# A decoder kernel whose layer norms get their log table from a small Ln in place of table loads written by hand

**Trace summary.** The page is one execution under the profiler, slowest core; times in us unless marked ns, Lnnn a source line. Parts: engine busy times, 40 slices in busy tenths (PEclk is TensorE's granted clock), DMA queues, the critical chain, the costliest instruction groups (busy, mean ns, idle before and its releaser), DMA issues. The chain is left out here.

```text
span 2600.5 us, 33345 instructions
## 1 busy us (share of the span) xinstructions
PE 2009.7 (77%) x12139; PEld 1248.1 (48%) x12139; DVE 1849.6 (71%) x2540; ACT 1213.2 (47%) x2059; POOL 927.4 (36%) x548
## 2 busy tenths in 40 slices
PE   2888774116499999999947799988994775799996
PEld 1457552002376666666634567763542332344442
DVE  4249884986777888888844465554543998999976
ACT  0013231544476766766722233323443883566654
POOL 1014443213146777777735222223101000443430
PEclk8988776658699999999979899998997998899998
DMA  3224655002438999999961000003325330000001
GB/s 145 65 97 168 247 186 227 16 0 82 148 122 270 261 276 268 260 278 265 254 176 57 1 1 1 1 1 129 97 82 196 129 120 0 1 1 1 1 1 65
DMA packets 119668, 305.39 MB, mean 117 GB/s; under 512 B 29521, under 2 KB 49489, under 8 KB 115922
## 3 DMA queue, kind: packets, MB, share of 16 engines
q1 hardware_dynamic: 98450, 252.44, 26.5%
q0 software_dynamic: 21056, 50.84, 10.3%
HBM read 215.54 MB, written 88.77 MB: 117 GB/s over the span
## 5 line engine op out<-in xcount | busy, mean ns | idle before, releaser
L1332 PE MATMUL x_group<-x_xt,x_gu 128*128 128x256 f16 x2640 | 361.5, 275 | 34.5 <-DVE x_part L1443 29.3
L1443 DVE SCALAR_TENSOR_TENSOR x_part<-x_group,x_scale,x_part 128x256 f32<-128x256 f32 x660 | 286.4, 474 | 95.3 <-ACT x_part L1385 86.8
L1298 POOL TENSOR_TENSOR x_part<-x_part 128x512 f32<-128x512 f32 x165 | 236.1, 1431 | 176.9 <-DVE x_part L1443 176.1
L1332 PEld LDWEIGHTS x_group<-x_xt,x_gu 128*128 128x128 fp8e4 x2640 | 229.5, 98 | 141.2 <-issue 60.0
L1385 ACT ACTIVATE x_part<-x_group,x_scale 128x256 f32<-128x256 f32 x660 | 265.1, 473 | 11.6 <-PE x_group L1332 11.4
L2444 POOL TENSOR_TENSOR f_part<-f_part 128x1024 f32<-128x1024 f32 x44 | 120.4, 2737 | 188.1 <-DVE f_part L2471 188.1
L157 PE MATMUL mean_n<-residual,const_tables 128*128 128x512 f32 x160 | 78.7, 647 | 137.8 <-PEq L764 101.6
L1779 POOL TENSOR_TENSOR c_pt<-c_pt,const_tables 128x1024 f32<-128x1024 f32 x32 | 75.8, 2370 | 259.8 <-ACT c_pt L1753 259.8
L2342 PE MATMUL f_group<-f_x_hi,f_raw 128*128 128x512 f16 x352 | 138.8, 394 | 32.0 <-DVE f_part L2471 24.5
L1289 POOL DMA_INDIRECT mixed_rows<-x_y,moe_rows x94 | 150.1, 1597 | 33.3 <-issue 19.9
L1349 PE MATMUL x_y_ps<-x_d_hi,x_h_hi 128*128 128x512 f32 x330 | 157.7, 478 | 2.5 <-ACT x_y L1407 1.8
(11 more groups left out here) (326 smaller groups left out, 4876.4 us busy)
## 6 DMA issues: line engine op xcount, KB each, us to landing
x_d_hi<-down_hi SPq DMA_DIRECT2D x50, 768.0 KB
x_d_lo<-down_lo SPq DMA_DIRECT2D x50, 768.0 KB
x_gu<-codes_gu SPq DMA_DIRECT2D x50, 384.0 KB, 7.2
p_w<-d_s SPq DMA_DIRECT2D x17, 768.0 KB, 7.6
down_hi<-p_hi SPq DMA_DIRECT2D x17, 768.0 KB, 4.5
down_lo<-p_lo SPq DMA_DIRECT2D x17, 768.0 KB, 6.3
aux<-ct SPq DMA_DIRECT2D x2, 4096.0 KB, 13.6
cross_values<-y_v_out SPq DMA_DIRECT2D x16, 512.0 KB, 2.8
```

The lines of the kernel that those rows point to most:

```text
L1298: pool.tensor_tensor(x[:, 0, :, :], x[:, 0, :, :], x[:, 1, :, :], ALU.add).then_inc(summed, 1)
L1332: mm = pe.matmul(group_ps[s % 2][:, q, :], codes[:, q, col:col + P], xt[u][:, k, q, :], start=k == 0, stop=k == 1)
L1443: dve.scalar_tensor_tensor(x, group_ps[s % 2][:, 2 + q, :], scale[v][:, o, 2 + q:3 + q], x, ALU.mult, ALU.add).then_inc(ev_dve, 1)
```

**Timings so far.**

- median of 3 runs: 2602.77 us (2596.96 to 2603.3)
- the profiled execution's own time: 2602.77 us
- span of the profiled execution: 2600.5 us
- TensorE matmul busy: 2009.7 us, 77%
- VectorE busy: 1849.6 us, 71%
- ScalarE busy: 1213.2 us, 47%
- GpSimd busy: 927.4 us, 36%
- table loads at L232, the layer norms: 6, 1283 ns each
- table loads at L807 and L811, the recurrence: 8 and 8, 1283 ns each
- table loads at L1989 and L2544: 1 and 1, 1283 ns each

**Computes.**

```python
def _layernorm(x, axis=-1, eps=1e-05):
    m = jnp.mean(x, axis=axis, keepdims=True)
    v = jnp.var(x, axis=axis, keepdims=True)
    return (x - m) / jnp.sqrt(v + eps)

# _L0_xattn_ref (WKV recurrence), each step
y_t = (e1 * aa + e2 * vt) / (e1 * bb + e2)

# _L1_xattn_ref: q and k, heads of 16
def _rmsnorm(t):
    return t * jax.lax.rsqrt(jnp.mean(t * t, axis=-1, keepdims=True) + EPS)

# _L1_ffn_ref, its end
rms = jnp.sqrt(jnp.mean(y * y, axis=-1, keepdims=True) + EPS)
return y / rms

x = _layernorm(x + _L0_attn_ref(x, ...))
x = _layernorm(x + _L0_xattn_ref(8, 256, 512, ..., x, ctx_2048))
x = _layernorm(x + _L0_ffn_ref(x, ...))
x = _layernorm(x + _L1_attn_ref(x, ...))
x = _layernorm(x + _L1_xattn_ref(x, ctx_2048, ...))
x = _layernorm(x + _L1_ffn_ref(x, ...))
```

**Patch.** Four loads of a named table set (one for Ln and Exp in the layer norm, in the norms of q and k and in the RMS norm, one for Ln in the recurrence) are taken out. What table a function needs is then left to the compiler's automatic loads. In the layer norm each of the 4 tiles gets an Ln of a 128 x 1 column ahead of its waits.

```diff
--- before.py
+++ after.py
@@ -22,8 +22,6 @@
 TT = 512
 NT = T // TT
 LN_EPS = 1e-5
-LOG = "natural_log"
-LOG_EXP = "natural_log_exp_and_others"
@@ -141,6 +139,7 @@
         halved = prepare_next is None
         base_pairs, ahead = g.pairs, 2 if halved else 1
         g.pairs += NT if halved else 0
+        primed = sb("primed", [P, 1])
         eps = g.const("eps")[:, 0:1]
@@ -229,10 +228,10 @@
                     act.wait_ge(var_ready, base + t - 1)
                 act.activation(squares[t % 2][:, :, :], centred[t][:, :, :], ACT.Square).then_inc(squares_ready, 1)
 
-            act.preload_act_table_set(LOG_EXP)
             square(0)
             square(1)
             for t in range(NT):
+                act.activation(primed[:, :], eps, ACT.Ln)
                 act.wait_ge(var_ready, base + t + 1)
                 if t >= 2:
                     act.wait_ge(normed, base + t - 1)
@@ -804,7 +803,6 @@
             def invert(n):
                 x = e[n % RING_E][:, :, :]
-                act.preload_act_table_set(LOG)
                 act.wait_ge(den_ready, n + 1)
                 act.activation(x, x, ACT.Ln).then_inc(logged, 1)
                 act.wait_ge(logged, n + 1)
```

**Effect.** The kernel now needs 0.88% more time.

The kernel after the change takes 2625.26 us (median of 4 runs, 2624.11 to 2626.89), against 2603.03 us for the kernel before in the same comparison (2596.96 to 2605.19): a ratio of 1.0088, 95% interval 1.0074 to 1.0102, 22 us slower.

A forecast was written before the change was run, and what follows sets the result against it. Stages run tile after tile, with ScalarE making each factor between TensorE's sum and VectorE's scaling. Halved norms 16, other layer norms 10, RMS norm 3, q and k 6, recurrence 0 sum to 35 us: 2637 us, range 2606 to 2652 us.

The forecast's parts named there:

- The automatic loads would give Ln one set and Exp another, so that the sets alternate: Where the change acts: Ln gets an Ln-only set, Exp its own; a layer-norm tile gains 2.8 us, small Ln included.
- The other end: Rival for all changed stages: Ln automatically gets the joint set, nothing alternates, about 2600 us; chance of within 0.3%: 0.16.
- An automatic load stands ahead of its function's wait and hides in idle time: On ScalarE: a 1283 ns load precedes its function's wait, so it costs only what idle time doesn't hide.
- Four us for a halved norm, four of them: Four halved layer norms: after idle time before Ln and queued VectorE scalings, an estimated 4 us remains each, 16 us in all.
- Five us for each of the two norms that aren't halved: Two other layer norms: Ln starts right behind its square, so 5 us on each, 10 us in all.
- The recurrence, nothing: Recurrence: keeps two loads in each piece, the first now automatic but still ahead of the wait; no added time.
- Three us for the RMS norm and six for q and k: RMS norm: ScalarE's cycle passes VectorE's, 3 us; q and k: Ln load hidden, Exp loads add 10.3 us, 6 counted.
- The sum of 35 us: Whole kernel: the predicted added time over layer norms, RMS norm, q and k, and recurrence, giving 2637 us.

**Why the prediction was right in its mechanism and too large in its sum.**

Here a "halved" norm is one of the four layer norms in which VectorE adds pairs of squares before TensorE sums them; the cross projection is the stage with the norms of q and k.

The main cause: without a load of the joint Ln and Exp set written by hand, the automatic loads bring a set for Ln that lacks Exp and then another for Exp, so that each Ln and Exp pair costs two loads of 1283 ns. Made to alternate in the six layer norms alone, the kernel before grew by 12.5 us (ratio 1.0049, 1.0035 to 1.0063); made to alternate for q and k and in the RMS norm alone, it grew by 10.1 us (1.0039, 1.0025 to 1.0052); the sum, 22.6 us, agrees with the 22.2 us of the change. With the joint set put back at the head of the layer norms, and the small Ln left in, the changed kernel took 2601.64 us, which is the time before.

- **The automatic loads would give Ln one set and Exp another, so that the sets alternate.** Right: 24 loads ahead of Ln and 24 ahead of Exp in the layer norms, 8 and 8 for q and k, 4 and 4 in the RMS norm. The Trainium skill's page "ScalarE: Activation LUTs", section "Table sets: the hidden batching unit", says that Ln and then Exp cost one load since a joint set has both. The runs agree where that set is loaded by hand (none of these loads remains in the norms); left to itself the choice was the alternation here.
- **The other end: the automatic load brings the joint set, about 2600 us.** It didn't come by itself. Loaded by hand in the layer norms, and kept behind them for all but the RMS norm, it gave 2601.64 us, no change, as forecast for this end.
- **An automatic load stands ahead of its function's wait and hides in idle time.** Right for the load ahead of Ln for q and k: Ln's wait for TensorE shrank from 25.2 to 17.7 us, and each of the eight Ln still waited 0.78 us or more behind its load. With a load added ahead of Ln alone in the layer norms, the kernel took 2602.99 us against 2603.11 us.
- **Four us for a halved norm, four of them.** Right for three: 25.7 us became 29.7 us. The reason is ScalarE's order and not the length of one chain. With one load a tile ahead of Exp a halved norm grew by 1.3 us, with one ahead of Ln by nothing, with both by 3.6 us, and the small Ln makes it 4.0 us (29.35 us without it, 29.73 us with it). Both together leave ScalarE no idle time: a tile took it 5.84 us. The size came out right in part by luck. I took it from 2.00 us of idle time ahead of one Ln and from 6.69 us of queued scalings; what absorbed the 10.7 us of new work were 6.10 us of idle time ahead of all four Ln and only 0.67 us by which the last factor had been early. The fourth halved norm decodes weights on VectorE between its tiles, and these filled part of the wait: 1.5 us.
- **Five us for each of the two norms that aren't halved.** This is the step that failed: they cost 0.3 us and 2.9 us, 3.2 us in place of 10. I read the slack ahead of Ln, which was nothing, since Ln started right behind the square. But the square itself had waited 4.40 us for the centred tile, whose mean comes behind another tile's variance sum on TensorE. Two loads and a small Ln made the Exp ahead of this square end 2.3 us later, and the square's wait took that up: it fell to 2.08 us, and the square started 13.78 us after the first centring in both kernels. So the cost of norm 3 lies at its end, where VectorE waited 1.83 us and 1.74 us for the last two factors, in place of 0.42 us. In norm 2 VectorE's last scaling took 5.91 us before, beside a GpSimd multiply that took 6.54 us; after the change the multiply ended 2 us earlier in the norm, and the last two scalings took 7.27 us. So it seems that VectorE waited for the factor in time that it had lost beside GpSimd before. With one load a tile ahead of Exp, norm 2 grew by 1.7 us, more than with both, and there the multiply took 6.54 us again. This is read from the traces and no run isolated it.
- **The recurrence, nothing.** Right: 96.38 us and 96.39 us, and still 96.39 us with all its 16 loads gone. VectorE sets its pace: before the change it was busy for 95.95 us of the 96.38 us.
- **Three us for the RMS norm and six for q and k.** The lengths grew by 2.3 us and 6.5 us, of which 1.3 us came back with the load at the stage's head. For q and k the Exp load lies on the way from variance to factor: VectorE's wait for the factor grew from 44.9 to 58.0 us over eight. That is 13.1 us, of which the Exp loads are 10.3 us. The other 2.8 us I had not seen: TensorE's variance sums took 35.5 us in place of 32.6 us, one of them at a granted clock of 0.68 in place of 1.00, after TensorE had stood idle for 3.18 us in place of 1.89 us.
- **The sum of 35 us** was 13 us above the 22 us measured. Of that the two norms that aren't halved are 6.8 us and the halved one that decodes 2.5 us. The load gone from the head of the cross projection is 1.3 us. In the two traces another 2.0 us lie in the stretch ahead of the first norm, which the change doesn't touch, and that is chance.

**What to carry to other kernels.**

Before you rely on automatic table loads, look whether two functions of one loop lie in different sets by default, and load a set that holds both once at the head. The loaded set is a state that lives on into the next stage, so a change of it can't be judged stage by stage: one hand-written load in the layer norms also freed the recurrence and the norms of q and k from theirs. When you take idle time off a new cost, follow the engine's order back over the instructions before it, since slack ahead of a square absorbed the loads of the tile before.

**What the runs showed of the hardware that was not expected.**

- Two costs of one engine in a tile are far from adding up: 1.3 us and 0.0 us for a halved norm alone, 3.6 us together. Ahead of the four Ln of the last norm ScalarE stood idle for 6.1 us without either load, 3.0 us with the load ahead of Exp, 0.9 us with the load ahead of Ln, and less than 0.1 us with both.
- A load by hand of the set that is loaded already is not left out: in both runs with one added load a tile, 24 loads of 1283 ns each were done.
- The TensorE clock can add to a cost elsewhere: in the cross projection 2.9 us of the new waiting come from variance sums that took 35.5 us in place of 32.6 us, behind a longer idle time of TensorE.
- A switch of the set cost no more than its load. In the last layer norm after the change Ln ended at 2603.99, the load ran from 2604.00 to 2605.28, and Exp started at 2605.30: 1.31 us between Ln and Exp. The Trainium skill's page "ScalarE: Activation LUTs", section "What ACT_TABLE_LOAD costs", gives 1283 ns for the load, as every row here, and about 1380 ns more for a drain; no such time stands between these instructions.
